# All nine context loads of the next batch issued at the start of a batch, in a fused cross-attention block

## The chip, the cores and the metric

One core of a Trainium2 chip runs the kernel. The metric is the device time in microseconds, the median of several executions. Engines are called PE (TensorE), DVE (VectorE), ACT (ScalarE), POOL (GpSimd) and SP (SyncE, which here only issues DMAs).

## The reference

A gated cross-attention block. `x` is 8 batches of 56 tokens of 512 features; the context is 8 batches of 1500 rows of 512 features.

```
xn   = layernorm(x)
q    = rope(xn @ wq)                    # 32 heads of 128
k, v = rope(ctx @ wk), ctx @ wv         # 8 key/value heads of 128, each serves 4 query heads
p    = softmax(q k^T / sqrt(128) + mask)
x    = x + tanh(g_xattn) * ((p v) @ wo)
x    = x + tanh(g_ffn) * lora_moe(layernorm(x))   # 4 experts of rank 16, top 2
```

All of it is in float32.

## The kernel before, in words

Each float32 operand of a product is split into a high part and a low rest, and a product is three matmuls (high by high, high by low, low by high). There are three parts: `query_part` makes all queries and writes them by head to DRAM (`q_dram`), `attention_part` goes over the 8 batches, and `output_part` multiplies by `wo` and does the experts.

In `attention_part` a batch has 8 steps, one per key/value head group g (`HKV`). The loop over batches 0 to 6 is a loop on the chip, the last batch is written out. In a step PE computes the scores of group g (`S`, six chunks), the keys of group g+1 (`K`, three chunks in four parts each, so K20 is the first part of chunk 2), values of one or two groups (`V`), the transposes of the probabilities (`T0` to `T5`) and the product with V (`PV`). The order of these tasks is written out by hand for each engine and kind of step. For the steps around the change (g=0 is an "even" step, g=1 an "odd" one) these lines matter:

```
PE  even: K00 S0 S1 K01 K02 S2 S3 K03 K10 S4 S5 K11 K12 K13 V40 K20 T0 T1 K21 ...
PE  odd:  S0 S1 K00 K01 S2 S3 K02 K03 S4 S5 K10 K11 K12 K13 K20 K21 T0 K22 T1 ...
DVE odd:  mask0 mask1 mask2 max0 mask3 mask4 mask5 max1 norm cos0 sin0 inv T0 rot0 ...
```

`norm` is `normalise(b, g)` (L919): it multiplies the previous group's output `o_sum` by `inv_b`, the reciprocals of the softmax sums, into `attn`. It waits for `inv_loaded`. `cos0` (L872) reads K chunk 0 out of its PSUM bank and frees it (`k_free`); there are two such banks, so K20 waits for `cos0`.

The reciprocals go through DRAM to be spread over 128 partitions. SP does this in each step: after the task `inv` on DVE it stores `inv_sum` (224 numbers, L608), waits until the store has landed, and loads it as a broadcast into `inv_b` (112 KB, L610). SP issues from one queue, in the order of its program, and its waits are waits of that queue. In step g of `batch(b, last)` it issues, in this order: the store of the previous group's `attn` (L579, 112 KB), the store of `inv_sum`, the load of `inv_b`, the load of `q` for group g+2 (L560, 112 KB), and before the change up to two loads of the next batch's context.

The context of a batch is 12 tiles of 125 rows by 512 float32 (`load_context`, L219, 250 KB each). They have nine slots (`STAGE_RING`): six in `stage` and three in `head_rows`. PE transposes them (`C0` to `C11`, L774) in step g=7 of the batch before theirs, into `cT`, from where all keys and values come. Tiles 9 to 11 reuse slots 0 to 2 and are loaded in g=7 as these come free. At the start of a batch SP waits until the first transposes `T0` of g=0 are done (`t_ready`); PE has then read all slots.

Of the kernel before, what the change touches and what calls it, by code (L numbers as in the profile page):

```python
# [35 lines left out]
STAGE_RING = STAGE_TILES + HEAD_TILES  # L36
# [64 lines left out]
def step_kind(g, last):  # L101
    return ("last" if last else "turn") if g == HKV - 1 else ("odd" if g % 2 else "even")
# [16 lines left out]
def t_place(kind, what, n):  # L119

    fills = t_fills(PE_STEP, kind)
    assert fills == t_fills(ACT_STEP, kind) == t_fills(DVE_STEP, kind)
    return fills.index((what, n))
# [7 lines left out]
def k_item(b, g, c=0):  # L131

    return b * K_ITEMS + g * NC + c


def sv_item(b, g, i=0):

    return b * SV_ITEMS + (V_AHEAD + (g // 2) * (2 * SCORES + VT) + (g % 2) * (SCORES + V_REST) + i)


def v_fill(g, m):

    return m - (0 if g % 2 else V_AHEAD)


def t_item(b, g, j, last):

    return b * T_ITEMS + (NT + g * PT + t_place(step_kind(g, last), "T", j))


def c_item(b, m):

    return b * T_ITEMS + (NT + (HKV - 1) * PT + t_place("turn", "C", m))


def wait_apart(eng, sem, value, passed):

    eng.wait_ge(sem, value)  # L160
    eng.sem_inc(passed, 1)
# [50 lines left out]
def context_views(ctx_in):  # L212
    return ctx_in.rearrange("b (t p) d -> b t p d", p=ST)


def load_context(nc, sp, shared, ctx_v, b, m):

    slot = m % STAGE_RING
    sp.dma_start(shared.c_slots[slot], ctx_v[bass.ds(b, 1), m].rearrange("b p d -> p (b d)")).then_inc(shared.stage_loaded[slot], 16)  # L219


def load_mask(sp, shared, mask, b):

    for r in range(2):
        sp.dma_start(shared.mask_t[r * SQ:(r + 1) * SQ, :],
                     mask[bass.ds(b, 1)].rearrange("b s n -> (b s) n")).then_inc(shared.mask_loaded, 16)


def load_wo(sp, shared, wo, g, u):

    sp.dma_start(shared.wo_raw[u], wo.rearrange("(g h p) n -> g p h n", h=REP, p=P)[bass.ds(g, 1)].rearrange(
        "g p h n -> p (g h) n")).then_inc(shared.wo_loaded[u], 16)


def load_attn(sp, shared, attn_dram, g, u):

    sp.dma_start(shared.attn_raw[u].rearrange("p b h s -> p (b h s)"),
                 attn_dram[bass.ds(g, 1), :, 1:B + 1].rearrange("g p b n -> p (g b n)")).then_inc(shared.attn_loaded[u], 16)
# [259 lines left out]
def attention_part(nc, ctx, shared, cT, ctx_in, mask, wo, q_dram, inv_dram, attn_dram):  # L498
# [44 lines left out]
    ctx_v = context_views(ctx_in)  # L543
# [13 lines left out]
    @block.sync  # L557
    def _(sp):
        def load_q(b, g):
            sp.dma_start(q_raw[:, g % 2], q_dram[g, :, bass.ds(b, 1)].rearrange("p b n -> p (b n)")).then_inc(q_loaded[g % 2], 16)  # L560


        for s in range(2):
            sp.sem_inc(attn_stored[s], 16)
        load_q(0, 0)
        sp.wait_ge(shared.q_stored[1], 16 * (HKV // 2 + 1))
        for m in range(STAGE_TILES, STAGE_RING):
            load_context(nc, sp, shared, ctx_v, 0, m)
        load_q(0, 1)
        for m in range(STAGE_RING, NT):  # L570

            sp.wait_ge(t_ready, m - STAGE_RING + 1)
            load_context(nc, sp, shared, ctx_v, 0, m)

        def store_attn(b, g):

            wait_apart(sp, attn_ready, b * HKV + (g + 1), sp_passed)
            u = (g - 1) % 2
            sp.dma_start(attn_dram[(g - 1) % HKV, :, bass.ds(b + (g > 0), 1)].rearrange("p b n -> p (b n)"), attn[:, u]).then_inc(attn_stored[u], 16)  # L579

        def batch(b, last):
            if not last:
                wait_apart(sp, t_ready, t_item(b, 0, 0, last) + 1, sp_passed)
            for g in range(HKV):
                if g == HKV - 1 and not last:
                    for m in range(STAGE_RING, NT):

                        wait_apart(sp, t_ready, c_item(b, m - STAGE_RING) + 1, sp_passed)
                        load_context(nc, sp, shared, ctx_v, b + 1, m)

                    wait_apart(sp, sv_free, RING + sv_item(b, g, SCORES), sp_passed)
                    load_mask(sp, shared, mask, b + 1)
                if g == HKV - 1 and last:


                    sp.wait_ge(k_lo, k_item(b, g, NC - 1) + 1)
                    sp.wait_ge(sv_ready, sv_item(b, g - 1, SCORES + v_fill(g - 1, VT - 1)) + 1)
                    for u in range(2):
                        sp.wait_ge(attn_stored[u], 16 * (b * steps2 + 2 + u))
                        load_attn(sp, shared, attn_dram, u, u)  # L600
                        if u == 0:
                            load_wo(sp, shared, wo, 1, 1)

                store_attn(b, g)

                wait_apart(sp, inv_ready, b * (HKV * HALVES) + (g + 1) * HALVES, sp_passed)
                with nc.allow_non_contiguous_dma("224 numbers"):
                    sp.dma_start(inv_dram[g].rearrange("h r -> r h"), inv_sum[:, :]).then_inc(inv_stored, 16)  # L608
                wait_apart(sp, inv_stored, b * (16 * HKV) + 16 * (g + 1), sp_passed)
                sp.dma_start(inv_b[:, :], inv_dram[g:g + 1].rearrange("g h r -> g (h r)").broadcast_to([P, GQ])).then_inc(inv_loaded, 16)  # L610
                if g + 2 < HKV or not last:

                    wait_apart(sp, q_lo, b * HKV + (g + 1), sp_passed)
                    load_q(b + (g + 2) // HKV, (g + 2) % HKV)
                if g == 1 and last:

                    load_wo(sp, shared, wo, 0, 0)
                if not last:

                    for m in range(2 * g, min(2 * g + 2, STAGE_RING)):  # L620
                        load_context(nc, sp, shared, ctx_v, b + 1, m)

        sp.sem_inc(inv_loaded, 16)
        with sp.Fori(0, B - 1) as b:
            batch(b, False)
        batch(B - 1, True)
        store_attn(B, 0)

# [702 lines left out]
```

## Time and profile before

| | |
|---|---|
| median of 3 runs | 2041.21 us |
| range of the runs | 2040.31 to 2046.18 us |
| profiled execution | 2046.18 us, span 2044.4 us |
| PE busy | 1993.9 us, 98% |
| DVE / ACT / POOL busy | 60% / 51% / 15% |
| mean granted clock of PE | 0.99 |
| DMA, mean over the span | 46 GB/s |

Times in rows are microseconds from the start of the span. A busy share near 100% says that PE rarely pauses, not that it is at its peak. A batch takes about 226.6 us, a step about 28. Batch 0 begins at about 127 us, batch 1 at about 354.

### The profile page before, as it was taken

The page shows a single profiled execution, that of the slowest core. Times are in us where ns is not written, and L with a number is a line of the kernel's source. Part 1 is how long each engine was busy: PE and PEld are TensorE (multiplying, and loading weights), DVE is VectorE, ACT ScalarE, POOL GpSimd, SP SyncE. Part 2 cuts the span into 40 slices and gives each one's busy share as a digit, 9 for nine tenths or more (in the row PEclk, how much of TensorE's full clock was granted, in tenths as well). Part 3 has the DMA queues.
Part 4 walks back from the last instruction along what each step waited for, and adds up shares of the span by engine and source line. Part 5 has one row for each costly group of instructions (what it writes and reads, how often), then busy time and mean ns, then how long its engine had stood idle before and what let it go on. Part 6 is the DMA issues. An engine that isn't in the chain of part 4 may idle for free. (4 is left out here: it accounts for less than half of the span.)

```text
span 2044.4 us, 36428 instructions
## 1 busy us (share of the span) xinstructions
PE 1993.9 (98%) x12372; PEld 1775.3 (87%) x12372; DVE 1235.8 (60%) x2639; ACT 1041.0 (51%) x1756; POOL 310.0 (15%) x221
## 2 busy tenths in 40 slices
PE   7999999999999999999999999999999999999798
PEld 7888888888889988998889998899888999899675
DVE  5755656566656666665756666666655666656434
ACT  5555545554545555555554455445555455554431
POOL 5501111101111111111111110111011111111200
PEclk9999999999999999999999999999999999999898
DMA  6711112211111212211111112211111111111360
GB/s 222 255 43 35 33 19 44 35 29 21 43 11 33 35 20 42 35 35 20 39 26 29 28 15 42 35 35 20 39 25 35 28 12 40 33 15 14 117 206 18
DMA packets 74962, 95.00 MB, mean 46 GB/s; under 512 B 22692, under 2 KB 49444, under 8 KB 74760
## 3 DMA queue, kind: packets, MB, share of 16 engines
q1 hardware_dynamic: 73608, 85.10, 20.0%
q10 hardware_dynamic: 1152, 7.34, 0.9%
q8 instruction: 111, 1.82, 0.4%
q14 instruction: 91, 0.75, 0.3%
HBM read 76.64 MB, written 15.77 MB: 45 GB/s over the span
## 5 line engine op out<-in xcount | busy, mean ns | idle before, releaser
L634 POOL TENSOR_TENSOR k_lo<-k_work,k_hi 128x500 fp32r<-128x500 f32 x192 | 243.9, 1283 | 1573.7 <-ACT k_hi L666 1573.7
L763 PE MATMUL sv_banks<-wv_hi,cT_hi 128*125 128x256 f32 x1536 | 443.7, 289 | 0.0
L763 PE MATMUL sv_banks<-wv_hi,cT_lo 128*125 128x256 f32 x1536 | 431.7, 281 | 0.0
L763 PE MATMUL sv_banks<-wv_lo,cT_hi 128*125 128x256 f32 x1536 | 431.5, 281 | 0.0
L959 DVE TENSOR_TENSOR pT<-t_banks,pT 125x448 fp32r<-125x448 f32 x384 | 236.2, 622 | 242.4 <-ACT pT L727 242.4
L934 DVE CUSTOM_DVE_ANT_0 prob<-sv_banks,mask_t 112x500 f32<-112x500 f32 x384 | 258.6, 678 | 190.5 <-PE sv_banks L787 184.6
L727 ACT ACTIVATE pT<-t_banks 125x448 fp32r<-125x448 f32 x384 | 205.0, 543 | 306.2 <-PE t_banks L799 305.2
L705 ACT ACTIVATE prob<-prob,neg_max 112x1500 f32<-112x1500 f32 x128 | 198.6, 1552 | 280.4 <-DVE neg_max L939 279.6
L747 PE MATMUL k_banks<-cT_hi,wk_hi 128*128 128x500 f32 x768 | 312.6, 407 | 10.0 <-issue 10.0
L747 PE MATMUL k_banks<-cT_hi,wk_lo 128*128 128x500 f32 x768 | 298.8, 389 | 0.0
L747 PE MATMUL k_banks<-cT_lo,wk_hi 128*128 128x500 f32 x768 | 298.6, 389 | 0.0
L763 PEld LDWEIGHTS sv_banks<-wv_hi,cT_hi 128*125 128x125 f32 x1536 | 285.7, 186 | 4.3
L763 PEld LDWEIGHTS sv_banks<-wv_hi,cT_lo 128*125 128x125 f32 x1536 | 286.3, 186 | 2.7
L763 PEld LDWEIGHTS sv_banks<-wv_lo,cT_hi 128*125 128x125 f32 x1536 | 285.8, 186 | 0.0
L816 PE MATMUL o_banks<-pT,v_hi 125*128 125x448 f32 x768 | 273.3, 388 | 3.3
L661 ACT ACTIVATE k_work<-k_banks 64x500 f32<-64x500 f32 x384 | 223.6, 582 | 13.8 <-PE k_banks L747 5.1
L799 PE MATMUL t_banks<-ident,prob 112*125 112x112 f32 x1536 | 221.3, 271 | 5.3 <-ACT prob L705 2.9
L799 PEld LDWEIGHTS t_banks<-ident,prob 112*125 112x125 f32 x1536 | 207.8, 189 | 18.9 <-issue 3.3
L896 DVE TENSOR_TENSOR v_lo<-sv_banks,v_hi 125x512 fp32r<-125x512 f32 x192 | 132.3, 689 | 136.8 <-ACT v_hi L680 136.8
L680 ACT ACTIVATE v_hi<-sv_banks 125x512 fp32r<-125x512 f32 x192 | 114.3, 595 | 190.5 <-PE sv_banks L763 190.3
L816 PE MATMUL o_banks<-pT,v_lo 125*128 125x224 f32 x768 | 193.9, 266 | 0.0
L747 PEld LDWEIGHTS k_banks<-cT_hi,wk_hi 128*128 128x128 f32 x768 | 145.8, 190 | 33.9 <-issue 11.7
(127 smaller groups left out, 2920.8 us busy)
## 6 DMA issues: line engine op xcount, KB each, us to landing
stage<-in_ctx_dram SPq DMA_DIRECT2D x72, 250.0 KB
attn_by_head<-attn SPq DMA_DIRECT2D x65, 112.0 KB, 1.7
wq_raw<-in_L_xattn_wq_dram SPq DMA_DIRECT2D x7, 1024.0 KB, 5.9
q_raw<-q_by_head SPq DMA_DIRECT2D x64, 112.0 KB, 4.9
inv_b<-inv_by_head SPq DMA_DIRECT2D x64, 112.0 KB, 5.0
head_rows<-in_ctx_dram SPq DMA_DIRECT2D x24, 250.0 KB
mask_t<-in_mask_BxSxS_ff_dram SPq DMA_DIRECT2D x16, 328.1 KB
stage<-in_L_xattn_wo_dram SPq DMA_DIRECT2D x4, 1024.0 KB, 5.7
```

The source lines that it names most:

```text
L634: nc.gpsimd.tensor_tensor(k[1][:, c * SC:(c + 1) * SC], k_rot[:, s], f32(k[0][:, c * SC:(c + 1) * SC]), ALU.subtract).then_inc(k_lo, 1)
L661: nc.scalar.activation(k_swap[lo * HALF:(lo + 1) * HALF, s], k_banks[(1 - lo) * HALF:(2 - lo) * HALF, s, 0:SC], ACT.Copy).then_inc(k_swapp ...
L680: nc.scalar.activation(v[0][:, 2 * m:2 * m + 2, :], sv_banks[0:ST, m % 2, :].rearrange("p (t n) -> p t n", t=2), ACT.Copy).then_inc(v_hi, 1)
L705: nc.scalar.activation(prob[n][:, :], prob[n][:, :], ACT.Exp, bias=neg_max[:, n:n + 1], accum_out=row_sum[:, n:n + 1]).then_inc(p_ready, 1)
L727: nc.scalar.activation(pT[:, n % PT_SLOTS, :, 0, :], t_banks[0:ST, t_bank, 0:2 * GQ].rearrange("p (t n) -> p t n", t=2), ACT.Copy).then_in ...
L747: mm = nc.tensor.matmul(k_banks[:, s, 0:SC], w[0][a][:, d, g * DH:(g + 1) * DH], cT[m][:, d, c * SC:(c + 1) * SC], start=(d == 0 and n == ...
L763: mm = nc.tensor.matmul(sv_banks[0:ST, m % 2, t * PAIR:(t + 1) * PAIR], cT[a][:, d, tile * ST:(tile + 1) * ST], w[1][mv][:, d, g * DH:g * ...
L799: mm = nc.tensor.transpose(t_banks[0:ST, s, col:col + ROWS], prob[h][:, (2 * j + t) * ST:(2 * j + t + 1) * ST], ident[0:ROWS, 0:ROWS])
L816: mm = nc.tensor.matmul(o_banks[:, g % 2, 0:(2 - a) * GQ], v[a][:, 2 * j + t, (g % 2) * DH:(g % 2 + 1) * DH], probs, start=(first and a == ...
L896: nc.vector.tensor_tensor(v[1][:, 2 * m:2 * m + 2, :], sv_banks[0:ST, m % 2, :].rearrange("p (t n) -> p t n", t=2), f32(v[0][:, 2 * m:2 * ...
L934: nc.vector.tensor_tensor_reduce(prob[h][:, c * SC:(c + 1) * SC], sv_banks[0:ROWS, n % 2, 0:SC], mask_t[:, c * SC:(c + 1) * SC], 1.0, LOWE ...
L959: nc.vector.tensor_tensor(pT[:, n % PT_SLOTS, :, 1, :], t_banks[0:ST, t_bank, 0:2 * GQ].rearrange("p (t n) -> p t n", t=2), f32(pT[:, n % ...
```

## The change

The nine loads of the next batch's context, tiles 0 to 8, were issued at the end of the steps g=0 to g=4 (two, two, two, two and one). Now all nine are issued in a row at the start of the batch, right after the wait for `T0` of g=0, and so ahead of the first `attn` store, `inv_sum` store, `inv_b` load and `q` load of the batch. The slots, the waits, the semaphores and the number of loads are the same. The last batch has no such loads.

```diff
         def batch(b, last):
             if not last:
                 wait_apart(sp, t_ready, t_item(b, 0, 0, last) + 1, sp_passed)
+                for m in range(STAGE_RING):
+                    load_context(nc, sp, shared, ctx_v, b + 1, m)
             for g in range(HKV):
                 if g == HKV - 1 and not last:
                     for m in range(STAGE_RING, NT):
...
                     load_wo(sp, shared, wo, 0, 0)
-                if not last:
-
-                    for m in range(2 * g, min(2 * g + 2, STAGE_RING)):
-                        load_context(nc, sp, shared, ctx_v, b + 1, m)
 
         sp.sem_inc(inv_loaded, 16)
```

## Rows read from the trace of the kernel before

**Rows 1.** The page's busy time of each engine, share of the span, instructions.

```profile
PE 1993.9 (98%) x12372; PEld 1775.3 (87%) x12372; DVE 1235.8 (60%) x2639; ACT 1041.0 (51%) x1756; POOL 310.0 (15%) x221
```

**Rows 2.** PE's waits in batches 0 to 6: us in total, times, longest.

```profile
PE k_banks L747 <- issue: 10.0, 6, 1.8
```

**Rows 3.** SP in order of time, g=0 of batch 1: start, duration, issue.

```profile
373.28 0.34 SPq L579 DMA_DIRECT2D attn_by_head<-attn  x1
375.51 0.33 SPq L608 DMA_DIRECT2D inv_by_head<-inv_sum  x1
382.57 0.32 SPq L610 DMA_DIRECT2D inv_b<-inv_by_head  x1
383.15 0.34 SPq L560 DMA_DIRECT2D q_raw<-q_by_head  x1
383.69 0.77 SPq L219 DMA_DIRECT2D stage<-in_ctx_dram  x2
```

**Rows 4.** PE and DVE in order of time, batch 1, g=0 and g=1.

```profile
368.90 1.02 PE L799 MATMUL t_banks<-ident,prob 112*125 112x112 f32 x8
...
391.49 0.39 PE L747 MATMUL k_banks<-cT_hi,wk_hi 128*128 128x500 f32 x1
...
390.12 0.39 DVE L919 TENSOR_TENSOR attn<-o_sum,inv_b 128x224 f32<-128x224 f32 x1
390.43 0.67 DVE L872 TENSOR_TENSOR k_work<-k_banks,k_tables 128x500 f32<-128x500 f32 x1
```

**Rows 5.** The page's DMA issues; then `inv_b`'s landings in batches 0 to 6.

```profile
q_raw<-q_by_head SPq DMA_DIRECT2D x64, 112.0 KB, 4.9
...
inv_by_head<-inv_sum SPq DMA_DIRECT2D x64, 0.9 KB, 6.7
...
DMA to landing us min/median/max: 4.3/5.0/5.8
```

**Rows 6.** A stretch of batch 1: length, PE busy (instructions), clock, DMA share, GB/s.

```profile
376.25:376.75 0.50, 0.50 (x5) 1.00 0.26 2
```

**Rows 7.** The same columns where the granted clock falls, batch 0 and batch 7.

```profile
95.50:99.50 4.00, 0.18 (x1) 1.00 0.32 127
99.50:100.00 0.50, 0.20 (x1) 0.78 1.04 414
100.00:106.50 6.50, 5.83 (x28) 0.50 0.52 185
...
1932.50:1936.00 3.50, 3.37 (x8) 0.50 0.42 126
```

**Rows 8.** Before batch 0: SP's issues, that `q_raw` load's landing, a stretch.

```profile
105.17 1.04 SPq L219 DMA_DIRECT2D head_rows<-in_ctx_dram  x3
106.25 0.35 SPq L560 DMA_DIRECT2D q_raw<-q_by_head  x1
106.65 3.85 SPq L219 DMA_DIRECT2D stage<-in_ctx_dram  x3
...
DMA to landing us min/median/max: 8.3/8.3/8.3
...
113.00:119.50 6.50, 5.70 (x42) 1.00 0.34 127
```

**Rows 9.** End of batch 7: an `inv_sum` store's issue, its landing, a stretch.

```profile
1914.78 0.33 SPq L608 DMA_DIRECT2D inv_by_head<-inv_sum  x1
...
DMA to landing us min/median/max: 12.6/12.6/12.6
...
1919.50:1920.50 1.00, 1.00 (x5) 0.50 0.03 7
```

**Rows 10.** SP in order of time, batch 0: `attn` stores of g=2, 4, 6.

```profile
201.44 0.38 SPq L579 DMA_DIRECT2D attn_by_head<-attn  x1
...
256.14 0.38 SPq L579 DMA_DIRECT2D attn_by_head<-attn  x1
...
311.19 0.34 SPq L579 DMA_DIRECT2D attn_by_head<-attn  x1
```

## The prediction

> **What bounds the kernel now.** Start with the busy shares [rows 1]: TensorE (PE) is busy for 98% of the span. PE's waits over batches 0 to 6 [rows 2] hold one group, 10.0 us in 6 pauses, and its releaser is "issue", not a transfer. So no context load is waited for: an earlier one has nothing to give back, and the question is whether something else becomes late. The loads share SyncE's (SP's) queue with a chain that an engine does wait for, so next read SP's issues in order of time for group g=0 of batch 1 [rows 3], then what PE and VectorE (DVE) do beside them [rows 4].
>
> The chain: DVE writes `inv_sum`, SP stores it (L608, 375.51), waits for the landing, issues `inv_b` (L610, 382.57), and only then the `q` load and two context loads. `inv_b` lands after 5.0 us in the median [rows 5], at 387.6. Its reader is `normalise` in g=1, which DVE starts at 390.12 [rows 4]: 2.5 us to spare. Behind `normalise` on DVE stands the cosine part of K chunk 0 (L872, 390.43, over by 391.1), which frees the bank that PE needs for K chunk 2 (K20 in PE's order), started at 391.49 [rows 4]. PE adds 0.4 us of cover, no more.
>
> **The change, part by part.** No operation is removed or added. Nine loads per batch, in 7 batches, move ahead of the `attn` store, the `inv` store, `inv_b` and the `q` load of g=0; groups 0 to 4 lose them.
>
> *Issue.* SP's wait on T0 of g=0 ends at about 369.5 (eight transposes, T0 and T1, take 1.02 us from 368.90 [rows 4]), before the `attn` store at 373.28. Two loads cost SP 0.77 us [rows 3], nine 3.5 us: 369.8 to 373.3, just hidden by the wait for `attn`. But in batch 0 three loads took SP 3.85 us when three loads and a `q` load were still outstanding [rows 8]: an issue can block on what is in flight. Nine may hold SP to about 381. That costs nothing extra, as the transfers stand in front of the next store anyway.
>
> *Transfer.* This is the term that matters. While only context loads move, the DMA share is 0.34 at 127 GB/s [rows 8], a third of 16 engines; other transfers reach 414 GB/s at a share of 1.04 [rows 7]. Nine loads are 9 x 256 KB = 2.304 MB, 18.1 us at 127 GB/s. First packets follow an issue by 0.8 us (375.51 [rows 3], 376.25 [rows 6]). Six loads and a `q` load (1.65 MB), issued from 105.17 on, were done at 119.5 [rows 8]: 13.5 us, 122 GB/s, by which nine take 18.9. For the nine I let the first packet come at 370.8, 1 us after the first issue. The nine drain at 388.9 to 389.7; I take 389.3. The Trainium skill's page "DMA: Bandwidth & Descriptors", section "Why a DMA increments its semaphore by 16 and not by 1", says that a transfer spreads over the largest number up to 16 that divides its slowest dimension; 125 rows would give 5 engines of 16, and the trace agrees (0.34).
>
> *Do later transfers queue behind them?* Twice the trace says yes. A `q` load issued at 106.25 behind three context loads landed after 8.3 us [rows 8], against a median of 4.9 [rows 5]. In the last batch an `inv` store issued at 1914.78 behind three big operand loads took 12.6 us [rows 9] against 6.7 [rows 5]. So the part of the `inv` store of g=0 that falls on the busy third of the engines queues.
>
> *The chain after the change.* The `attn` store goes ahead, 0.3 us (112 KB at 414 GB/s): 389.6. Normally the `inv` store lands 5.5 to 5.8 us after its last packet (issue 375.51, packets until 376.75, SP goes on at 382.57 [rows 3, 6]); behind the backlog of rows 9 it was 7.4 to 7.9 after the drain (1919.5 to 1920, landing 1927.4). Between 5.5 and 7.9 I take 6.7, since it is like either: 396.3, range 394.6 to 397.6. SP then issues `inv_b`, +0.1, which lands in 4.3 to 5.8, median 5.0 [rows 5]: 401.4, range 399.1 to 403.5. Against 390.12, `normalise` is 11.3 us late (9.0 to 13.4), and PE stops at K20 for 0.4 less, 10.9 us (8.6 to 13.0). PE works in order, so nothing fills that; DVE has no backlog behind it, as the cosine part comes at once.
>
> *The clock.* PE stopped for the 4 us before 99.5, and the granted clock fell from 1.00 (2.4 GHz) to 0.50 (1.2 GHz) within the next half microsecond; it stayed there to 106.5 with PE busy again [rows 7]. In the last batch PE came back at 1932.5 and had 0.50 to 1936.0 [rows 7]. A stop of 11 us should bring the same: 3.5 to 6.8 us of work at half speed lose 1.75 to 3.4. I take 2.6.
>
> *What is late next.* The `q` load for g=2 follows `inv_b` by 0.6 us [rows 3] and lands as fast; its reader on ScalarE stands behind T1 of g=1, which PE issues after K20, so it moves along. The stores of g=1 shift with PE. From g=1 to g=2 the same chain has more room: stores of even groups lie 54.7 us apart [rows 10], g=0 to g=1 takes 17 (373.3 to 390.1), which leaves 37 us for 12 us of chain. The three later loads and the mask in g=7 stay.
>
> *The sum.* 10.9 + 2.6 = 13.5 us per batch, x 7 = 94.5. The profiled execution took 2046.18 us (span 2044.4), so 2140.7. It lies 5.0 above the median of the runs, 2041.21; in terms of that, 2135.7. Low: (8.6 + 1.75) x 7 = 72, 2114. High: (13.0 + 3.4) x 7 = 115, 2156.
>
> **The rivals.**
>
> *The loads drain in time: no change, 2041.* At the 414 GB/s of rows 7 the nine would need 5.6 us and be gone at 376.4, as the `inv` store's first packets come. Nothing changes as long as the drain ends less than 2.5 + 0.4 us after those packets, by about 379.5; from there on each microsecond counts 7 times. Against it: a third of the engines in every stretch of loads alone. The same page of the Trainium skill, in its anatomy of a DMA, fits a time as 2 us plus the bytes at 436 GB/s (for GpSimd's path); that is 7.3 us for the nine, thus no change here, and the 127 GB/s of the rows speak against it. Chance 0.10.
>
> *Half of it: 2059 to 2104.* Engines take the short store in between the loads, or it waits for some of them only. `normalise` is 3 to 6 us late and PE stops for 2.6 to 5.6: 18 to 39 us, and up to 24 more where the clock falls. For it: the store is only 0.9 KB. Against: the 12.6 us of rows 9. Chance 0.12.
>
> *Faster.* The loads might now cost PE something by being in flight. Between the `attn` stores of g=2 and g=4 lie 54.70 us with four loads, between g=4 and g=6 55.05 with one [rows 10]: no sign of it. At most the 10.0 us of pauses in rows 2 could be won, 2031, and it counts from 6 us on, so two thirds of them would have to be due to the loads. Chance 0.03.
>
> **How the numbers follow.** Forecast 0.75, half of it 0.12, no change 0.10, faster 0.03. About 0.3%, 6 us, is what a measurement of this kernel can tell from no change. The two slower cases make 0.87, same 0.10, faster 0.03. The forecast's own range is 2114 to 2156. The clock's share and the tail of a queued store rest on two cases each, so I widen to 2165 above, and below into the half case to 2075, which leaves out some 2 in 10.
>
> **What would show it.** In the changed profile: nine L219 issues right after T0 of g=0, the later ones long; a DMA share of a third for some 18 us; the `inv` store of g=0 landing near 396 on rows 3's scale; among DVE's waits a row for `attn` from `inv_b`, 7 times, about 11 us each; PE idle before K20 for as long, and a granted clock of 0.5 after it. Wrong would make it: a share near 1 while the nine move, an `inv` store that lands in about 7 us, or PE pausing with the clock up (then about 2117).

## The result, and the profile after

The changed kernel takes 2132.39 us in the median of 4 runs (2131.00 to 2134.57), the kernel before 2040.76 (2039.85 to 2046.18): a ratio of 1.044, 95% interval 1.042 to 1.047. On another chip, with the kernel before beside it, it was 2125.66 against 2039.77, 1.042 (1.041 to 1.044). The forecast was 2136.

The profiled execution of the changed kernel took 2117.36 us (span 2115.6), 14 us less than the quickest of its timed runs, so it shows where the time goes, but less of it: 71.2 us over the profiled execution of before, which lay 5 us above its own median, where the medians differ by 91.6. The busy line of the page answers to [rows 1]. PE's busy time is up by 15 us, its share down by 3 points.

```profile
PE 2009.1 (95%) x12372; PEld 1787.3 (84%) x12372; DVE 1235.5 (58%) x2639; ACT 1040.8 (49%) x1756; POOL 309.9 (15%) x221
```

PE's and DVE's waits in the batches 0 to 6 (total, times, longest) answer to [rows 2]. The old group "issue" is nearly as it was (10.0 before). New is one chain of waits: DVE for `inv_b`, and PE for DVE's cosine part (L870, which was L872), 7 times each.

```profile
PE k_banks L745 <- DVE k_work L870: 60.2, 7, 9.1
PE k_banks L745 <- issue: 8.8, 6, 1.8
...
DVE attn L917 <- DMA inv_b<-inv_by_head: 64.4, 7, 9.7
```

Next SP in order of time for batch 1, against [rows 3]. Batch 0's loss has shifted everything: T0 of g=0 starts at 378.65, 9.75 us later than in [rows 4]. The first six loads are issued in 3.63 us, the last three take 6.18, and the `attn` store another 1.47: SP is held by what is in flight. `inv_sum` was ready at 385.1 and went out at 391.52.

```profile
379.49 3.63 SPq L219 DMA_DIRECT2D stage<-in_ctx_dram  x6
383.31 6.18 SPq L219 DMA_DIRECT2D head_rows<-in_ctx_dram  x3
389.85 1.47 SPq L579 DMA_DIRECT2D attn_by_head<-attn  x1
391.52 0.34 SPq L610 DMA_DIRECT2D inv_by_head<-inv_sum  x1
404.67 0.34 SPq L612 DMA_DIRECT2D inv_b<-inv_by_head  x1
405.25 0.36 SPq L560 DMA_DIRECT2D q_raw<-q_by_head  x1
```

Landings in batches 0 to 6, the `inv` store first, then `inv_b`, against [rows 5]. The maximum of 13.1 us is that of g=0; the batch 1 store alone shows the same number. `inv_b` itself isn't slower.

```profile
DMA to landing us min/median/max: 6.0/6.4/13.1
...
DMA to landing us min/median/max: 3.5/4.4/5.2
```

The burst in stretches of batch 1 (length, PE busy, clock, DMA share, GB/s), as in [rows 8]: a third of the engines at 128 GB/s, over by about 402. That is 21.5 us after 380.5. From 394 to 397 the rate is only 44 GB/s.

```profile
384.00:390.00 6.00, 6.00 (x50) 1.00 0.33 128
394.00:397.00 3.00, 3.00 (x15) 1.00 0.36 44
401.00:402.00 1.00, 0.42 (x2) 1.00 0.31 110
402.00:402.50 0.50, 0.00 (x0) 1.00 0.20 54
```

DVE and PE where it ends, against [rows 4]. The numbers in brackets are the idle time just before. `normalise` waited 9.68 us for `inv_b`, then K20 starts after 9.08 us of idle PE. Its matmuls stand 0.42 us apart (410.50 excepted) where they were 0.23 apart.

```profile
409.46 0.39 DVE L917 TENSOR_TENSOR attn<-o_sum,inv_b 128x224 f32<-128x224 f32 x1 [9.68 <-DMA inv_b<-inv_by_head]
409.77 0.67 DVE L870 TENSOR_TENSOR k_work<-k_banks,k_tables 128x500 f32<-128x500 f32 x1
...
410.50 0.79 PE L745 MATMUL k_banks<-cT_hi,wk_hi 128*128 128x500 f32 x1 [9.08 <-DVE k_work L870]
...
411.91 0.62 PE L745 MATMUL k_banks<-cT_hi,wk_hi 128*128 128x500 f32 x1
412.33 0.62 PE L745 MATMUL k_banks<-cT_hi,wk_lo 128*128 128x500 f32 x1
```

The granted clock around it, as in [rows 7]: 1.00 when PE has just stopped, 0.50 (1.2 GHz) while it waits and for more than 5 us after it is back, then 1.00 (2.4 GHz) again.

```profile
403.00:405.00 2.00, 0.00 (x0) 1.00 0.00 0
407.00:410.00 3.00, 0.00 (x0) 0.50 0.23 77
410.50:416.00 5.50, 5.50 (x18) 0.50 0.09 21
416.50:420.00 3.50, 3.50 (x29) 1.00 0.42 4
```

### The profile page after: what moved, and what is told of

Its sections match the earlier page's. It is cut to its first block and busy times, and to the rows that moved or that the text cites. A ratio compares the mean times of both kernels' runs of the same rounds, so it can differ in the third digit from the quotient of the medians.

```text
span 2115.6 us, 36428 instructions
## 1 busy us (share of the span) xinstructions
PE 2009.1 (95%) x12372; PEld 1787.3 (84%) x12372; DVE 1235.5 (58%) x2639; ACT 1040.8 (49%) x1756; POOL 309.9 (15%) x221
## 5 line engine op out<-in xcount | busy, mean ns | idle before, releaser
L745 PE MATMUL k_banks<-cT_hi,wk_hi 128*128 128x500 f32 x768 | 319.4, 416 | 68.9 <-DVE k_work L870 60.2
L745 PE MATMUL k_banks<-cT_lo,wk_hi 128*128 128x500 f32 x768 | 302.9, 394 | 0.0
L797 PE MATMUL t_banks<-ident,prob 112*125 112x112 f32 x1536 | 226.1, 275 | 4.4 <-ACT prob L703 2.9
L797 PEld LDWEIGHTS t_banks<-ident,prob 112*125 112x125 f32 x1536 | 213.2, 193 | 19.0 <-issue 3.3
```

The lines of the kernel that those rows point to most:

```text
L745: mm = nc.tensor.matmul(k_banks[:, s, 0:SC], w[0][a][:, d, g * DH:(g + 1) * DH], cT[m][:, d, c * SC:(c + 1) * SC], start=(d == 0 and n == ...
L797: mm = nc.tensor.transpose(t_banks[0:ST, s, col:col + ROWS], prob[h][:, (2 * j + t) * ST:(2 * j + t + 1) * ST], ident[0:ROWS, 0:ROWS])
```

## Experiments

All of them start from the changed kernel. Each was timed beside the kernel before on the same chip; ratios are to that.

### The burst behind the chain

```diff
-                for m in range(STAGE_RING):
-                    load_context(nc, sp, shared, ctx_v, b + 1, m)
             for g in range(HKV):
...
+                if g == 0 and not last:
+                    for m in range(STAGE_RING):
+                        load_context(nc, sp, shared, ctx_v, b + 1, m)
```

The lines stand where the two loads of g=0 stood before the change.

> The nine loads are issued in a row as in the changed kernel, but behind the inv store, inv_b and the q load of g=0 (where the first two stood before). Queue theory: the burst only hurts because it stands ahead of the chain of g=0. Behind it, it drains some 18 us after 384 on the scale of the kernel before, at 402; the chain of g=1 then ends near 413, and its reader comes at 428. No wait of DVE for inv_b, and 2041 us, within 0.3% of the kernel before. Rival, the burst itself costs (PE or the clock suffer from nine loads in flight, or the next chain is hit as well): clearly slower, 2080 to 2132 us.

Measured: 2037.95 us against 2037.85, ratio 0.9998 (0.9989 to 1.0008). SP in batch 1 shows the burst behind the chain. It holds SP even longer, and the `inv` store of g=1 (394.60) lands after up to 15.0 us, but nobody waits: DVE's only wait for `inv_b` is the one of batch 7 (3.3 us).

```profile
372.66 0.33 SPq L608 DMA_DIRECT2D inv_by_head<-inv_sum  x1
379.27 0.32 SPq L610 DMA_DIRECT2D inv_b<-inv_by_head  x1
379.85 0.34 SPq L560 DMA_DIRECT2D q_raw<-q_by_head  x1
380.39 6.01 SPq L219 DMA_DIRECT2D stage<-in_ctx_dram  x6
386.58 5.36 SPq L219 DMA_DIRECT2D head_rows<-in_ctx_dram  x3
392.27 2.14 SPq L579 DMA_DIRECT2D attn_by_head<-attn  x1
394.60 0.46 SPq L608 DMA_DIRECT2D inv_by_head<-inv_sum  x1
```

So nine loads in flight cost nothing by themselves. Their place ahead of the chain of g=0 does.

### The same place, all DMA engines

```diff
-    sp.dma_start(shared.c_slots[slot], ctx_v[bass.ds(b, 1), m].rearrange("b p d -> p (b d)")).then_inc(shared.stage_loaded[slot], 16)
+    rows = ctx_v[bass.ds(b, 1), m].rearrange("b p d -> p (b d)")
+    for part in (slice(0, 112), slice(112, ST)):
+        sp.dma_start(shared.c_slots[slot][part, :], rows[part, :]).then_inc(shared.stage_loaded[slot], 16)
...
-        eng.wait_ge(stage_loaded[slot], b * (16 * loads) + 16 * (m // STAGE_RING + 1))
+        eng.wait_ge(stage_loaded[slot], b * (32 * loads) + 32 * (m // STAGE_RING + 1))
```

> The changed kernel with each context load split into 112 rows and 13 rows, so that nearly all of a load can be spread over all DMA engines instead of a third of them. Queue theory: the same bytes at the same place drain in 6 to 8 us instead of 18 to 21, before or just after the inv store's own packets; inv_b lands at most 1 us late: 2041 to 2050 us, with a DMA share near 0.9 in the burst. Rival, the order on SP or the number of bytes ahead of the store is what costs: as the changed kernel or, with 18 issues instead of 9, slower, 2132 us and more.

Measured: 2039.86 us, ratio 1.0006 (0.9995 to 1.0017). The burst of batch 1 in two stretches: the share is 0.86 instead of 0.33, at 242 GB/s, and it is over by 378, 11 us after its first issue at 367.06.

```profile
368.00:376.50 8.50, 8.50 (x66) 1.00 0.86 242
...
378.00:380.00 2.00, 1.89 (x12) 1.00 0.09 10
```

It wasn't the 6 to 8 us that was expected, since 18 issues take SP 9 us, and the `inv` store left at 376.85, about 4 us after it was ready. That used up the spare time and no more: DVE waits 4.6 us in 6 times for `inv_b`. The same bytes at the same place are harmless once they are spread.

### Six and four loads first

```diff
-                for m in range(STAGE_RING):
+                for m in range(6):
                     load_context(nc, sp, shared, ctx_v, b + 1, m)
...
+                if g == 1 and not last:
+                    for m in range(6, STAGE_RING):
+                        load_context(nc, sp, shared, ctx_v, b + 1, m)
```

The other kernel has 4 in place of 6.

> Only six of the nine loads go first, the other three at the end of g=1. Queue theory: the drain ends 3 x 2.02 = 6.1 us earlier. In the profile of the changed kernel normalise waited 9.0 to 9.7 us, so 3.0 to 3.6 here, PE 2.6 to 3.2 and little or no loss of clock; if the timed runs wait longer than the profiled one, up to 5 us per batch: 2059 to 2076 us. Rival, what costs is that SP itself is held by blocked issues and sends the inv store 4.5 us late (385.0 ready, 391.5 issued in the changed kernel): six loads take SP only 3.6 us and hold nothing, so 2041 us.

Measured: 2066.25 us, ratio 1.0134 (1.0118 to 1.0151), inside the expected range. DVE's waits for `inv_b` (8 with the one of batch 7) and PE's for DVE:

```profile
DVE attn L920 <- DMA inv_b<-inv_by_head: 23.6, 8, 3.9
...
PE k_banks L748 <- DVE k_work L873: 17.6, 7, 3.3
```

SP in batch 1. The six issues take 3.60 us, but the rival isn't quite excluded by that alone: the `attn` store behind them blocks for 2.11, and the `inv` store goes at 378.73, about 0.6 us late. Its landing, 12.2 us instead of 6.7, is what costs.

```profile
372.46 3.60 SPq L219 DMA_DIRECT2D stage<-in_ctx_dram  x6
376.42 2.11 SPq L579 DMA_DIRECT2D attn_by_head<-attn  x1
378.73 0.44 SPq L610 DMA_DIRECT2D inv_by_head<-inv_sum  x1
390.93 0.34 SPq L612 DMA_DIRECT2D inv_b<-inv_by_head  x1
```

> Four loads first, five at the end of g=1. With six, normalise waited about 3 us per batch; two loads fewer take 4.0 us off the backlog, so the wait is gone: within 0.3% of the kernel before, 2035 to 2044 us. If the loss grew with the number of loads from the first on, without a threshold, four would cost about two thirds of six, 2057 us.

Measured: 2040.92 us against 2039.77, ratio 1.0006 (0.9997 to 1.0016). In batch 1 the `inv` store took from 374.95 to 383.69, 8.7 us, and the spare time held:

```profile
374.95 0.34 SPq L610 DMA_DIRECT2D inv_by_head<-inv_sum  x1
383.69 0.34 SPq L612 DMA_DIRECT2D inv_b<-inv_by_head  x1
```

So there is a threshold. Above it each load costs what it takes to move: `normalise` waits 64.4 / 7 = 9.2 us with nine (9.9 in a second profile, below) and 21.9 / 7 = 3.1 with six (23.6 less the 1.7 of batch 7), 2.0 to 2.2 us for each of the three loads between; a load of 256 KB at 127 GB/s is 2.02.

### Normalise later on DVE

```diff
-    "odd": ("mask0 mask1 mask2 max0 mask3 mask4 mask5 max1 norm cos0 sin0 inv T0 rot0 T1 T2 cos1 V0 sin1 rot1 T3 T4 Q V1 "
+    "odd": ("mask0 mask1 mask2 max0 mask3 mask4 mask5 max1 cos0 sin0 T0 rot0 T1 T2 cos1 V0 sin1 rot1 norm inv T3 T4 Q V1 "
```

> The changed kernel, nine loads first, but in odd steps DVE does normalise and the reciprocals behind the rotation of K chunk 1, some 12 us later, so that the cosine part of chunk 0 no longer stands behind the wait for inv_b. Theory: the late inv_b reaches PE by that one place only; the inv store and inv_b are as late as in the changed kernel, but PE doesn't stop: 2041 to 2055 us. Rival, PE is held by something else too (the q load for g=2, which comes behind inv_b, or bandwidth): 2080 us or more.

Both `norm` and `inv` of the odd steps move. Measured: 2044.57 us against 2037.85, ratio 1.0031 (1.0021 to 1.0042). The `inv` store is as late as in the changed kernel (landing up to 13.3 us), and still nearly all of the loss is gone, since nothing that PE needs stands behind the wait. The rest may come from the two tasks now ahead of T3: a new, small group among PE's waits.

```profile
PE o_banks L814 <- DVE pT L957: 3.9, 7, 0.8
```

### The changed kernel again, and the clock

First the changed kernel itself, as a measure beside the next one.

> The changed kernel itself, beside the next three on one chip. 2128 to 2134 us again; its profiled execution took 2117 us at a mean granted clock of 0.976, the timed ones 2131 to 2135 at 0.971 to 0.973. If that gap is chance of where the clock falls, this profile may lie anywhere between.

Measured: 2125.66 us (2124.90 to 2126.68), mean granted clock 0.975 in each run, and its profiled run is the quickest again, but by 1 us only. The first profile's distance of 14 us did not come back.

```diff
+                if what == "K" and n == (2, 0) and g == 1 and not last:
+                    pe.wait_ge(t_free, t_item(b, g, 0, last) + 1)
+                    for _ in range(36):
+                        nc.tensor.matmul(t_banks[:, t_place(kind, "T", 0) % 2, 0:SC], w[0][0][:, 0, 0:DH],
+                                         cT[0][:, 0, 0:SC], start=True, stop=True)
```

> The changed kernel with 36 additional matmuls of 500 columns (8.1 us at full clock), whose result nobody reads, in front of K20 in g=1, so where PE stops for about 9 us. They fill most of the stop. If 2 to 3 us per batch of the loss are the clock, as predicted, it stays at 1.00 and the time falls by 12 to 24 us against the changed kernel beside it: 2107 to 2118 us. If the loss is the wait alone, nothing changes. If the extra matmuls delay K20, it is slower.

Measured: 2110.15 us (2108.21 to 2112.13), 15.5 less than the changed kernel beside it, though PE does 252 matmuls more. The mean clock of the profiled run is 0.992 instead of 0.975. PE's wait before K20 in the changed kernel, then in this one:

```profile
PE k_banks L745 <- DVE k_work L870: 64.8, 7, 9.7
```

```profile
PE k_banks L745 <- DVE k_work L875: 10.8, 7, 1.8
```

The stop is 64.8 us there, and 10.8 + 7 x 36 x 0.226 = 67.7 here: 2.9 more of stop, and 15.5 less of time. So the clock is worth 18.4 us, 2.6 per batch. With the stop that makes 83 of the 86 us between this changed kernel and the one before. 3 us stay unassigned. PE's busy time agrees: 2010.4 us for the changed kernel, and 2049.8 less the 57 of the added matmuls, 1992.8, for this one, 17.6 less.

### A queue of their own for the store and `inv_b`

```diff
+                if what == "swap" and n == 2 and g == 0:
+                    act.wait_ge(inv_ready, b * (HKV * HALVES) + HALVES)
+                    with nc.allow_non_contiguous_dma("224 numbers"):
+                        act.dma_start(inv_dram[0].rearrange("h r -> r h"), inv_sum[:, :]).then_inc(inv_stored, 16)
...
+                if what == "out" and g == 0:
+                    act.wait_ge(inv_stored, b * (16 * HKV) + 16)
+                    act.dma_start(inv_b[:, :], inv_dram[0:1].rearrange("g h r -> g (h r)").broadcast_to([P, GQ])).then_inc(inv_loaded, 16)
```

SP leaves both out for g=0 and keeps the nine loads first.

> The changed kernel, nine loads first on SP, but the inv store and the inv_b load of g=0 are issued by ACT, whose transfers have a queue of their own on the same engines. Theory A, the store waits because it stands behind the loads in SP's queue: with a queue of its own it is served between their packets, lands in 6 to 9 us, normalise is at most 2 us late: 2038 to 2055 us. Theory B, what counts is that a third of the engines is busy, or the store's completion waits for earlier work of those engines whatever its queue: as the changed kernel, 2110 to 2132 us. A blocked issue on ACT would show as a long DMA issue there and make ACT late.

Measured: 2073.06 us, ratio 1.0153 (1.0129 to 1.0178). Neither theory had it. The store is indeed served between the loads' packets, though not as if they weren't there: it lands 9.6 us after its issue in batch 1, where SP's took 13.1 and an undisturbed one 6.7. It is there at 389.2, when the loads haven't drained: from 389.2 to 391.0 the DMA share is still 0.29. `normalise` waits 12.6 us in 7 times. But ACT has a new wait, for a load that none of my accounts had taken as critical:

```profile
ACT q_hi L675 <- DMA q_raw<-q_by_head: 37.7, 7, 6.2
```

It is the `q` load for g=2, still in SP's queue behind the nine, where the `attn` store blocks SP for 5.49 us:

```profile
377.79 7.24 SPq L219 DMA_DIRECT2D head_rows<-in_ctx_dram  x3
385.38 5.49 SPq L579 DMA_DIRECT2D attn_by_head<-attn  x1
391.12 1.55 SPq L560 DMA_DIRECT2D q_raw<-q_by_head  x1
```

Hence one kernel more, with this issue on ACT too:

```diff
+                    act.wait_ge(q_lo, b * HKV + 1)
+                    act.dma_start(q_raw[:, 0], q_dram[2, :, bass.ds(b, 1)].rearrange("p b n -> p (b n)")).then_inc(q_loaded[0], 16)
```

> As the kernel in which ACT issues the inv store and inv_b of g=0, and ACT issues the q load of g=0 for g=2 as well, right behind inv_b. There the inv store landed after 9.6 to 10.3 us instead of 13.1, normalise waited only 1.8 us per batch, but the q load, still in SP's queue behind the nine loads, made ACT wait 5.4 us per batch, and the time was 2073 us. If that new wait is what was left, it goes: normalise 1 to 2 us late 7 times, 2047 to 2057 us, and no ACT wait for q. If the rest came from the loads in flight as such, it stays near 2073 us.

Measured: 2051.97 us against 2041.08, ratio 1.0055 (1.0039 to 1.0072). ACT's wait is gone. PE's wait for DVE, 6.4 us, is part of the 10.9 us that it still costs; PE's busy time of 1997.0 us, 6 more than the 1991.1 of the kernel with four loads first, is near the rest. The waits:

```profile
DVE attn L927 <- DMA inv_b<-inv_by_head: 12.4, 8, 2.2
...
PE k_banks L755 <- DVE k_work L880: 6.4, 7, 1.6
```

Moving three transfers (0.9 KB and twice 112 KB) out of the loads' queue thus takes some 75 of the 86 us away, and the burst is where it was. No kernel here is faster than the one before, and none points to one: no load was ever waited for.

## Why the prediction was right

**The chain and its spare time.** Right. With four loads first there was no loss, with six there was. The point from which it counts, `inv_b` about 2.5 us late, lies between: the store's landing was 8.7 us with four (2 later than usual) and 12.2 with six.

**Issue.** SP was held by blocked issues until 389.5, which is 379.7 on the scale of before, where 381 was forecast. That this costs nothing extra is supported only in part: with six loads the store was issued 0.6 us late and came late all the same, but with nine it was issued 6.4 us after it was ready, and no run tells this delay from the queue behind it. The nine loads drained at 402, 392.3 on the scale of before, where 389.3 was forecast: 21.5 us, 107 GB/s over the whole burst. The rate of 127 to 128 held until the two stores joined at 391.5, and was 44 from 394 to 397. Whether the stores cause this isn't shown.

**The queue.** Right, and tested from four sides: behind the chain no loss, spread over all engines none, in another queue most of it gone, with fewer loads `normalise` waits 2.0 to 2.2 us less for each, down to none. One point was missed: a queue of its own doesn't free the store altogether (9.6 us, not 6.7).

**The landing after the drain.** Mis-sized. 6.7 us were forecast between the drain and the landing of the `inv` store; it landed at 404.6, less than 3 us after 402, and some 2 us after the last bytes moved (the share is 0.20 to 402.5 and 0.00 from 403), where 5.5 to 7.9 were taken. Why it is shorter behind a backlog stays open. Late drain and early landing nearly cancel: 394.9 on the scale of before, 396.3 forecast. `inv_b` took 4.8 instead of 5.0. `normalise` waited 9.2 us in the mean of the first profile and 69.0 / 7 = 9.9 in the second, where 11.3 were forecast, and PE stopped 8.6 and 9.3 against 10.9.

**The clock.** 2.6 us per batch were forecast, from two cases in the trace. The busy PE gives 2.5 to 2.6. In the first profile PE's busy time rose by 15.2 us for the same 12372 matmuls, 2.2 per batch. It is measured from a profile of before whose clock was at 0.50 in two short stretches as well (length, PE busy, clock, DMA share, GB/s):

```profile
1263.80:1266.80 3.00, 3.00 (x8) 0.50 0.04 11
1492.60:1495.60 3.00, 3.00 (x9) 0.50 0.02 5
```

So 2.2 is rather too low. The 60.2 of stop and these 15.2 make 75.4, 4 more than the 71.2 between the two profiles; 1.2 of them are shorter pauses of the group "issue", the others stay unassigned.

**The sum.** 94.5 us forecast, 91.6 by the first medians and 85.9 by the second. The stop was mis-sized by 1.6 to 2.3 us per batch, 11 to 16 us in all. So the median of 2132 lies closer to the 2136 than the terms deserve, and that is luck. Against the two first profiles (71.2) the sum is 23 us too high; 5 of these are the profile of before, which lay that much above its median. Why the timed runs took 14 us more than the profiled one stays open. Their mean clock was 0.971 to 0.973 against 0.976, which makes about 7 us, less what fell into PE's pauses: (1 - 0.973) x 2131 = 57.5 against (1 - 0.976) x 2115.6 = 50.8.

**What is late next.** The `q` load for g=2 moves along with `inv_b` in the changed kernel, as forecast: there is no ACT wait for it. It became the critical one as soon as `inv_b` was freed.

**The rivals.** "The loads drain in time" was the case of the kernel that spreads each load over all engines, and with it came the time that this rival named. So its condition was right, and the 127 GB/s in the rows decided. By the rule of the Trainium skill's page "DMA: Bandwidth & Descriptors", section "Why a DMA increments its semaphore by 16 and not by 1" (the largest number up to 16 that divides the slowest dimension), 112 rows give 16 engines; the share of 0.86 agrees.

## What to carry to other kernels

Before issuing a transfer earlier, look at what is issued behind it in the same queue, and how much time the reader of each of those has to spare: a small store that someone waits for costs the backlog in front of it, less the spare time. Read the DMA share while such a transfer runs alone: 0.33 says that only a third of the engines works, and here the same bytes, spread over all, moved at 242 GB/s instead of 127. And when PE's stop is several microseconds long, add the time at the lower clock after it.

## What the hardware showed beyond that

An issue on SP blocks with several loads in flight. In batch 1 of the changed kernel the first loads took 0.3 us each, the sixth 1.0, the seventh to ninth 1.7 to 2.3, near the 2.0 that one load takes to move, and a 112 KB store behind them 1.5 us. In the kernel with a queue of its own for the `inv` store that issue took 5.5. A transfer of 0.9 KB in another queue was delayed by the burst too, by 3 to 4 us of landing. And a stop of PE of 9 us costs 2.6 us more in clock: filling it with matmuls that nobody reads made the kernel 15.5 us faster.
